# The second tile's value half in a home of its own, and three reorderings around it

**Profile.** How to read it: one execution, slowest core, us unless ns; L and a number is a source line. 1 busy time by engine, 2 the same in 40 slices (tenths; PEclk the granted TensorE clock), 3 DMA queues, 4 the chain that set the end, 5 groups by cost and what they waited for, 6 DMA issues and landing times.

```text
span 581.8 us, 7975 instructions
## 1 busy us (share of the span) xinstructions
PE 568.7 (98%) x2982; PEld 475.9 (82%) x2982; DVE 456.1 (78%) x509; ACT 398.3 (68%) x533; POOL 1.7 (0%) x7
## 2 busy tenths in 40 slices
PE   7989999999999999999999999999999999999998
PEld 4878888888888888888888888888888886767887
DVE  5888787777878898889788978787878777887742
ACT  5777777777777787777777867676767664586321
POOL 1000000000000000000000000000000000000000
DMA  8577778777767777787778777767676753000201
GB/s 308 176 233 231 247 226 252 214 228 225 230 217 254 237 259 230 250 249 256 221 254 249 256 226 248 220 219 226 216 225 212 228 187 144 1 2 2 72 1 37
DMA packets 33238, 115.89 MB, mean 199 GB/s; under 512 B 4080, under 2 KB 4784, under 8 KB 32944
## 3 DMA queue, kind: packets, MB, share of 16 engines
q1 hardware_dynamic: 32768, 115.05, 62.6%
q10 hardware_dynamic: 432, 0.33, 0.2%
HBM read 114.84 MB, written 0.52 MB: 198 GB/s over the span
## 4 chain that ended last, share of the span: by engine, by line
PE 89%; DMA 3%; ACT 3%; DVE 3%; issue 1%; SPq 0%; DVEq 0%
PE ps L372 43%; PE ps L316 21%; PE ps L334 11%; PE ps L841 4%; DMA rawn<-in_ctxn 2%; PE ps L873 2%; PE ps L545 2%; DMA rawt<-in_ctxt 1%; PE ps L731 1%; PE ps L479 1%; ACT w L660 1%; PE ps L638 1%; PE ps L667 1%; DVE nl L240 1%; DVE zl L349 1%
## 5 line engine op out<-in xcount | busy, mean ns | idle before, releaser
L372 PE MATMUL ps<-nh,zh 128*128 128x512 f32 x392 | 144.4, 390 | 2.5 <-ACT zh L348 2.5
L372 PE MATMUL ps<-nh,zl 128*128 128x512 f32 x392 | 144.3, 390 | 0.1
L372 PE MATMUL ps<-nl,zh 128*128 128x512 f32 x392 | 144.1, 389 | 0.0
L349 DVE TENSOR_TENSOR zl<-zf,zh 128x1024 fp32r<-128x1024 f32 x49 | 60.1, 1226 | 79.7 <-ACT zh L348 79.7
L240 DVE TENSOR_TENSOR nl<-rawn,nh 128x1024 fp32r<-128x1024 f32 x98 | 116.6, 1221 | 7.3 <-ACT nh L237 4.8
L237 ACT ACTIVATE nh<-rawn 128x1024 fp32r<-128x1024 f32 x98 | 103.0, 1059 | 24.2 <-DMA rawn<-in_ctxn 23.1
L226 DVE TENSOR_TENSOR tl<-rawt,th 128x1024 fp32r<-128x1024 f32 x96 | 112.9, 1218 | 0.0
L221 ACT ACTIVATE th<-rawt 128x1024 fp32r<-128x1024 f32 x96 | 96.3, 1052 | 1.5 <-DMA rawt<-in_ctxt 1.4
L344 ACT ACTIVATE zf<-ps 128x512 f32<-128x512 f32 x98 | 58.1, 597 | 48.6 <-PE ps L334 43.0
L372 PEld LDWEIGHTS ps<-nh,zh 128*128 128x128 f32 x392 | 73.4, 188 | 18.4 <-ACT zh L348 3.3
L372 PEld LDWEIGHTS ps<-nh,zl 128*128 128x128 f32 x392 | 73.4, 188 | 16.2 <-DVE zl L349 1.0
(11 more groups left out here) (175 smaller groups left out, 597.2 us busy)
## 6 DMA issues: line engine op xcount, KB each, us to landing
rawn<-in_ctxn SPq DMA_DIRECT2D x98, 512.0 KB, 6.8
rawt<-in_ctxt SPq DMA_DIRECT2D x96, 512.0 KB, 5.0
h_s<-in_wg SPq DMA_DIRECT2D x4, 512.0 KB, 7.2
h_s<-in_wu SPq DMA_DIRECT2D x4, 512.0 KB, 7.2
wds<-in_wd SPq DMA_DIRECT2D x4, 512.0 KB, 5.1
raw<-in_ctxt SPq DMA_DIRECT2D x2, 512.0 KB, 8.7
h_s<-in_wvt SPq DMA_DIRECT2D x2, 512.0 KB, 8.0
wq_s<-in_wq SPq DMA_DIRECT2D x1, 1024.0 KB, 8.7
```

The costliest lines, as they stand in the source:

```text
L349: ZL[b] = put("vector", lambda e: e.tensor_tensor(zl[b % 2][:], zf[:], zh[b % 2][:], ALU.subtract), [ZH[b]] + av, "zl")
L372: AV[b] = put("tensor", lambda e, z=z, n=n, i=i, j=j, r=r: e.matmul(bank(4 + r), z[:, j * T + r * P:j * T + r * P + P], n[:, j * D:(j + 1) ...
```

**Starting point.**

| what | value |
|---|---|
| time, median of 3 runs | 581.14 us (580.13 to 581.35) |
| the profiled execution: its time, its span | 583.67 us, 581.8 us |
| TensorE (PE) busy | 568.7 us, 98% of the span |
| VectorE (DVE) busy | 456.1 us, 78% |
| ScalarE (ACT) busy | 398.3 us, 68% |
| granted TensorE clock | 1.0 of full |
| DMA | 115.89 MB, mean 199 GB/s |
| time TensorE waited for `zh` before the value passes | 2.5 us in 2 waits, the longest 1.7 us |

**Computes.**

```python
# x: (256, 512)   ctx: (25088, 512)
n  = layernorm(x)
qp = n @ Wq.T + bq                      # 256 x 128
kp = ctx @ Wk.T + bk                    # 25088 x 128
vp = ctx @ Wv.T + bv                    # 25088 x 512
x  = x + sigmoid(qp @ kp.T / sqrt(128)) @ vp
n  = layernorm(x)                       # latents, rotary parts, 16 heads, causal softmax
x  = x + attention(n) @ W_o
n  = layernorm(x)
e  = argmax(n @ gate_w.T)               # one expert of 8 for each row
x  = x + (relu(n @ wg[e])**2 * (n @ wu[e])) @ wd[e]
```

**Change tried.**

- The second half of tile 1's values is loaded into `h_s` (through its view `wst`) instead of the second half of `rawn`. The load waits for the eight transposes of `h_s` in the head. The second half of tile 2's values then waits for the split of tile 0's instead of tile 1's.
- The load of the query weights `wq_s` (1 MB) waits for the landing of the last value half too.
- In the head, the key passes of tile 0 by the first half (`wkh`, then `wkl`) stay in front; the query projection comes next, and the passes by the second half follow it.
- In the tail, the up projection of the values is made in two parts of 256 columns, for the first rows around the transposes of the second. The rotary work of the first rows comes after the copy of those transposes, and the query projection waits for `turned`, no longer for `spread`.
- In the last unit of attention, the transposes `turns(5)` and `a_pv(4)` come before `a_spread`, and the copies of the transposes before the statistics of the norm.

```diff
--- before.py
+++ after.py
@@ -194,6 +194,8 @@
         HALF = (slice(0, TILE // 2), slice(TILE // 2, TILE))
         n_rd, t_rd, n_ld, t_ld = {}, {}, {}, {}
 
+        wst = h_s[:].rearrange("p a b -> p (a b)")
+
         def raw_t(b):
             return raw1 if b == 1 else rawt
 
@@ -201,10 +203,15 @@
             old = [] if b < 2 else t_rd[0, k] if b == 2 else t_rd[b - 1, k]
             t_ld[b, k] = dma("sync", raw_t(b)[:, HALF[k]], ctxt[b][:, HALF[k]], f"dt{k}{'b' if b == 1 else ''}", old)
 
+        KW = {}
+
+        def raw_n(b, k):
+            return wst if (b, k) == (1, 1) else rawn[:, HALF[k]]
+
         def load_n(b, k):
-            n_ld[b, k] = dma("sync", rawn[:, HALF[k]], ctn[b][:, HALF[k]], f"dn{k}", n_rd.get((b - 1, k), ()))
-
-        KW = {}
+            old = [] if b == 0 else hm if (b, k) == (1, 1) else n_rd[0, 1] if (b, k) == (2, 1) else n_rd[b - 1, k]
+            n_ld[b, k] = dma("sync", raw_n(b, k), ctn[b][:, HALF[k]], "dn1b" if (b, k) == (1, 1) else f"dn{k}", old)
+
         for k in range(2):
             load_t(0, k)
         DWQ = dma("sync", wq0[:, 0:512], wqt, "dwq")
@@ -234,18 +241,19 @@
         def split_n(b, k, later=False):
             n, s_ = HALF[k], b % 2
             av = [AV[b - 2]] if b >= 2 else [m for k_ in range(2) for m in t_rd[1, k_]] if b else []
-            Nh[b, k] = put("scalar", lambda e: e.activation(nh[s_][:, n], rawn[:, n], ACT.Copy), [n_ld[b, k]] + av, "nh")
+            Nh[b, k] = put("scalar", lambda e: e.activation(nh[s_][:, n], raw_n(b, k), ACT.Copy), [n_ld[b, k]] + av, "nh")
 
             def low():
-                Nl[b, k] = put("vector", lambda e: e.tensor_tensor(nl[s_][:, n], rawn[:, n], nh[s_][:, n], ALU.subtract),
+                Nl[b, k] = put("vector", lambda e: e.tensor_tensor(nl[s_][:, n], raw_n(b, k), nh[s_][:, n], ALU.subtract),
                                [n_ld[b, k], Nh[b, k]] + av, "nl")
                 n_rd[b, k] = [Nh[b, k], Nl[b, k]]
-                if b + 1 < NB:
+                if (b, k) == (0, 1):
+                    load_n(2, 1)
+                elif b + 1 < NB and (b, k) != (1, 1):
                     load_n(b + 1, k)
 
             return low if later else low()
 
-        wst = h_s[:].rearrange("p a b -> p (a b)")
         WZ = put("gpsimd", lambda e: e.memset(wz[:], 0.0), (), "wz")
         for k in range(14):
             put("tensor", lambda e: e.matmul(bank(7), wz[:, 0:P], wz[:], start=True, stop=True), [WZ])
@@ -284,14 +292,14 @@
             return f
 
         low_t = [split_t(0, k) for k in range(2)]
+        hm = [first_rows(0)]
         for c in range(2):
             first_keys(wkh, th, c, [WKH, Th[0, 0]], opens=c == 0)
-        hm = [first_rows(0), first_rows(1)]
+        hm.append(first_rows(1))
         WK = put("vector", lambda e: e.tensor_tensor(wkl[:], wk_s[:], wkh[:], ALU.subtract), [WKH], "wkl")
-        for c in range(2, 4):
-            first_keys(wkh, th, c, [Th[0, 1]])
-        for c in range(4):
-            KW[0] = first_keys(wkl, th, c, [WK], mark="kw" if c == 3 else None)
+        for c in range(2):
+            first_keys(wkl, th, c, [WK])
+        load_n(1, 1)
         tp = [bank(6 + r).rearrange("p (c n) -> p c n", c=4) for r in range(2)]
         hm = [put("scalar", lambda e: e.activation(hT[:, :, 0:P], tp[0], ACT.Copy, scale=2.0), [hm[0]], "lne_a"),
               put("vector", lambda e: e.tensor_scalar(hT[:, :, P:T], tp[1], 2.0, None, ALU.mult), [hm[1]], "lne_v")]
@@ -301,6 +309,10 @@
         for c in range(4):
             QP_PE = put("tensor", lambda e, c=c: e.matmul(bank(6)[:, 0:T], wq0[:, c * P:(c + 1) * P], hT[:, c, :],
                                                           start=(c == 0), stop=(c == 3)), hm + [DWQ], "qp" if c == 3 else None)
+        for c in range(2, 4):
+            first_keys(wkh, th, c, [Th[0, 1]])
+        for c in range(2, 4):
+            KW[0] = first_keys(wkl, th, c, [], mark="kw" if c == 3 else None)
         for c in range(4):
             KP[0] = first_keys(wkh, tl, c, [Tl[0, c // 2]], mark="kp" if c == 3 else None)
 
@@ -426,7 +438,7 @@
                 if b >= 15 and b % 2 and len(DUP) < len(ups):
                     up_load(len(DUP))
                 if b == NB - 3:
-                    DWQ2 = dma("sync", wq_s[:], wq, "dwq2", t_rd[NB - 1, 0] + t_rd[NB - 1, 1])
+                    DWQ2 = dma("sync", wq_s[:], wq, "dwq2", t_rd[NB - 1, 0] + t_rd[NB - 1, 1] + [n_ld[NB - 1, 1]])
                 if b == NB - 2:
                     DWO = dma("sync", wo_s[:], wo, "dwo", n_rd[NB - 1, 0] + n_rd[NB - 1, 1])
                     DWD = [dma("sync", wds[k][:], wd[:, 2 * k:2 * k + 2, :].rearrange("p a b -> p (a b)"), f"dwd{k}",
@@ -559,7 +571,12 @@
                 KT[r] = put("tensor", lambda e, t=t: e.matmul(bank(b_k)[:, P * t:P * t + P], kup_s[:, P * t:P * t + P],
                                                               ckv[:, n], start=(t == 0), stop=(t == 3)), [X1[r]],
                             "k" if t == 3 else None)
-            VT[r] = put("tensor", lambda e: e.matmul(bank(b_v), ckv[:, n], vup_s[:], start=True, stop=True), [], "v")
+            values_up(r, b_v, 0)
+
+        def values_up(r, b_v, k):
+            w = slice(T * k, T * k + T)
+            VT[r] = put("tensor", lambda e: e.matmul(bank(b_v)[:, w], ckv[:, half(r)], vup_s[:, w], start=k == 0, stop=k == 1),
+                        [], "v" if k else None)
 
         ROT, KA, QA, VE = {}, {}, {}, {}
 
@@ -598,17 +615,20 @@
         latents(0, 1, 2, 4, 6, [])
         X1[1], RS[1] = norm_stats(1, 3, [XM[1]])
         k_copies(0, 4)
-        VE[0] = put("scalar", lambda e: e.activation(v_s[:, 0, :], bank(6), ACT.Copy), [VT[0]], "ve_a")
         HN.append(norm_rows(1, RS[1]))
         m = transposes(h_s, 1, 0, [HN[1], HT[0]], "lnt")
+        values_up(0, 6, 1)
+        VE[0] = put("scalar", lambda e: e.activation(v_s[:, 0, :], bank(6), ACT.Copy), [VT[0]], "ve_a")
+        HT.append(put("vector", lambda e: e.tensor_scalar(hT[:, :, half(1)], chunks(0), 2.0, None, ALU.mult), [m], "lne_v"))
         f = turned(0, 0, 2, QR[0])
-        HT.append(put("vector", lambda e: e.tensor_scalar(hT[:, :, half(1)], chunks(0), 2.0, None, ALU.mult), [m], "lne_v"))
         spread(0, 0, qa, f)
         latents(1, 5, 7, 3, 0, [YB[1]])
+        values_up(1, 0, 1)
         table(ACT.Exp)
-        spread(1, 0, ka, turned(1, 0, 1, KR[0]))
+        KT0 = turned(1, 0, 1, KR[0])
+        spread(1, 0, ka, KT0)
         k_copies(1, 3)
-        query(0, bank(1)[:, 0:T], [ROT[1, 0], HT[1], DWQ2])
+        query(0, bank(1)[:, 0:T], [KT0, HT[1], DWQ2])
         QT = query(1, bank(1)[:, T:2 * T], [])
         spread(0, 1, qa, turned(0, 1, 7, QR[1]))
         f = turned(1, 1, 5, KR[1])
@@ -793,14 +813,15 @@
         table(ACT.Sqrt)
         XO = [project_o(0, 6, [EX[4, 1]])]
         X2 = [None, None]
-        f = a_spread(1, 4, [a_sums(1), EX[4, 0]])
-        a_spread_out(1, 4, f)
+        f = a_sums(1)
         turns(5)
-        X2[0], RS[0] = norm_stats(0, 6, [XO[0]])
         a_evac(5, 0, "scalar")
         a_evac(5, 1, "scalar")
+        a_pv(4)
+        f = a_spread(1, 4, [f, EX[4, 0]])
+        X2[0], RS[0] = norm_stats(0, 6, [XO[0]])
+        a_spread_out(1, 4, f)
         HN[0] = norm_rows(0, RS[0])
-        a_pv(4)
         a_pv(5)
         a_norm(1)()
 
```

**Predicted.** The prediction took TensorE, busy for 98% of the span, to bound the kernel. It summed 581.14 - 2.1 - 1.1 + 0.55 - 0.2 - 0.6 = 577.7 us, 8 in 10 between 576.4 and 579.5.

**Outcome.** Change in run time: -0.23%.

| what | before | after |
|---|---|---|
| time, median of 11 runs each | 581.24 us (580.13 to 582.26) | 579.85 us (579.61 to 580.59) |
| ratio after to before, 95% interval | | 0.9977 (0.9968 to 0.9987) |
| the profiled execution: its time, its span | 583.67 us, 581.8 us | 579.98 us, 578.2 us |
| TensorE, VectorE, ScalarE busy | 568.7, 456.1, 398.3 us | 569.3, 456.6, 398.1 us |

The change gains 1.4 us, or 0.23%. The forecast was 577.7 us, and its range ended at 579.5. Yet the two profiled spans lie 3.6 us apart, nearly what was forecast (3.45 us). The profiled execution of before took 2.4 us more than the median of its kernel, that of after 0.1 us more, so the distance between these two traces is not the distance between the medians.

A forecast was written before the change was run, and what follows sets the result against it.

The forecast's parts named there:

- waits for value halves, tile 1 and last tile: Stream: TensorE's waits for `zh` and `zl` go, -2.1 us in tile 1 and -1.1 us in the last tile.
- regrouped head: Head: a rounding waits for later `wkl` passes and delays `qph` and `kph` on ScalarE, +0.55 us.
- latents and queries in the tail: Tail: the 0.78 us wait before the second latents shrinks by the moved half projection, about -0.2 us.
- last attention unit: Tail: `a_spread` fills the 0.67 us wait before the last `a_pv`, and the chain moves up, about -0.6 us.
- The other side: Head and stream: the early half delays tile 2's loads, ScalarE waits for `rawt`, 581.8 us; held unlikely, slower 0.03.

**Why the prediction was wrong.**

The direction was right: the change makes the kernel faster, by 1.4 us in the first medians. The size was not: the time is 2.15 us above the forecast and 0.35 us above its range. The measured outcome is the sum of a gain in the stream, a gain in the last attention unit, and a loss in the head. The table sets what was forecast beside what separates the trace of the whole change from two traces of the old kernel: the one that the forecast was read from, whose execution took 583.67 us, and a second one at 581.36 us, near the medians of that kernel (581.24 to 581.97 us).

| part | forecast, us | against the first trace, us | against the second trace, us |
|---|---|---|---|
| waits for value halves, tile 1 and last tile | -3.2 | -3.40 | -1.78 |
| regrouped head | +0.55 | +0.37 | +1.00 |
| latents and queries in the tail | -0.2 | +0.16 | +0.17 |
| last attention unit | -0.6 | -0.7 | -0.79 |
| sum | -3.45 | -3.6 | -1.40 |

The last column comes from the starts of the first scores (14.73 us before, 15.73 after), of the last tile's first passes by `zl` (480.29 and 479.51), of the first attention scores (509.01 and 508.40) and from the spans (579.6 and 578.2).

- **The waits for the value halves (the step that failed most).** The forecast took 2.1 us of waiting off in tile 1 and 1.1 us in the last tile. The mechanism was right: with the second value half of tile 1 in a home of its own, TensorE no longer waits for the rounded sigmoid weights `zh` in tile 1, and with the query weights held back it no longer waits in the last tile. The home alone gave a ratio of 0.9970, the late weights alone 0.9981. The size was not. The forecast read both waits from the one trace of the old kernel and subtracted them from the median of the runs, but that traced execution took 583.67 us, against 581.24 us for the median. For its own trace the term fits (3.40 us against 3.2). Most of that execution's excess, 1.62 of the 2.2 us between the two spans of the old kernel, sat in the very waits that were subtracted: the second trace has 0.90 us where the first has 1.73 us of waiting for `zh` in tile 1, and none for `zh` in the last tile where the first has 0.74. Against the second trace the change takes away 1.8 us, 1.5 us in tile 1 and 0.25 us behind it. In the medians the home alone gained 1.7 us and the late weights alone 0.8 us. So the waits of a usual execution are worth 1.8 us by the trace and some 2.4 us by these two runs, not 3.2.
- **The head (a term mis-sized, by the same slip).** The forecast saw that the rounding of tile 1's first half would wait for the last key pass by `wkl` and push the query's and the key's parts back on ScalarE. It charged 0.55 us, starting from a key part (`kph`) at 14.62 us. That start was late because in that execution the second half of tile 0 had come 0.7 us late; the third of a microsecond that the regrouping was said to hide exists only there. In all four later traces with the old order of the head the key part starts between 13.84 and 14.22 us. With the old order put back and the rest of the change kept, the kernel took 579.02 us and started its first scores at 14.71 us; the whole change took 579.85 and 579.89 us and started them at 15.73 and 15.59 us. So the regrouping costs about 0.9 us. The three were not timed side by side. By the ratios to the old kernel, 0.9944 against 0.9964 and 0.9977, the cost would be 1.2 and 1.9 us; the rows of the head itself give 0.9 to 1.0 us. With the query's part moved ahead of that rounding on ScalarE, 0.46 us of it came back (579.43 us).
- **Latents and queries.** The forecast took off 0.2 us, since half of the value projection fills a wait before the second latents. That wait did shrink, from 0.78 to 0.35 us. But TensorE meets a new wait of 0.42 us before the first attention scores, and the stretch from the last tile to these scores is 0.17 us longer instead of 0.2 us shorter. The rows on VectorE suggest why. The rotary work now stands behind the copy of the transposes, and VectorE begins its copies of the queries at 506.67 us, 0.38 us after ScalarE; in the old kernel both began at 507.24. This cause was not run by itself.
- **The last attention unit.** The forecast took off 0.6 us, since other work fills the wait of 0.67 us there. It is filled, and the stretch from the first attention scores to the end is 0.79 us shorter. No run made this change alone. But the kernel with everything except the regrouped head gained 2.95 us, 0.5 us more than the two changed loads gained one by one, and the two traces give 0.6 us for the tail as a whole.
- **The other side.** The forecast named as its strongest risk that the early load would delay the loads of tile 2 and cost ScalarE and the stream what was won. It didn't: there is no wait of TensorE in the stream of the trace after.

The main cause of the outcome: 1.8 us of waits for value halves (by the second trace) and 0.8 us in the last attention unit are taken away, the regrouped head gives 0.9 to 1.0 us back, and the queries 0.2 us. That leaves 1.4 us. Without that regrouping the same change is at 0.9944 of the old kernel instead of 0.9977 and 0.9964.

**What to carry to other kernels.**

Before a wait is subtracted from a median, compare the profiled execution's own time with that median: if it is 2.4 us above it, as here, the waits for transfers in it may not be the usual ones, and a term of 3 us can be one of 2. A second trace of the same kernel shows it. When work is regrouped on one engine, follow the mark that it moves: here the last `wkl` pass released a rounding on ScalarE, and all that stood behind this rounding in ScalarE's list, the query's part too, which needed nothing from it, went with it.

**What the runs showed of the hardware.**

The same kernel, on the same data, took from 580.13 to 585.55 us in 69 timed executions, the first profiled one apart. The whole change took 579.60 to 580.59 us in 21. With the home alone the times spread over 3.0 us, with the late weights alone over 3.3 us; with both, over 1.0 us or less.

Two things lie in this spread. One is the granted clock. It is on record for 58 executions of the old kernel: in 11 of them its mean was 0.997 or 0.994, and these took 581.96 to 585.55 us; in the other 47 it was 0.999 or 1.0, and these took 580.41 to 583.57 us. With one of the two waits removed the clock was at 0.997 in 2 of 24 executions, each the slowest of its kernel (582.41 and 583.25 us), and in the 37 with both removed (the whole change and its two variants) it was never below 0.999. Without the executions at 0.997 and below no median moves by more than 0.1 us, so the comparisons stand. The other is the waits: at 0.999 and above the times of the old kernel still spread over 3.2 us on one chip and 1.3 us on the other, those with one wait removed over 1.65 us each, those with both over 1.0 us or less. Whether long waits bring the clock down, or something else does, is not shown. No trace of an execution at 0.997 was kept, and the first trace of the old kernel, with the longest waits and 583.67 us, has a clock of 1.0.

A transfer of 512 KB for the last tile's second value half took 6.7, 5.8 and 6.5 us in the three traces where 1 MB of query weights ran beside it, and 4.5 to 5.4 us in the five where it did not. The Trainium skill, on the page "DMA: Bandwidth & Descriptors", section "Latency and other measured facts", gives the access latency of HBM as 0.2 us on average and 2 us at high load. The traces agree in direction: 0.4 to 2.2 us more beside the weights. They can't tell that latency from the time which the bytes of the weights take on the same DMA engines.
